# The last threshold of each search is decided by VectorE instead of GpSimd, in a two-step graph diffusion with nucleus masking

## What was changed

GpSimd now runs one level fewer in each tile (the ones before the last), records the threshold and the mass of each of them, and then raises `p_ready`. The last level's two sums still come from ScalarE. VectorE waits for them itself and makes the mass, and in step 0 the next threshold: four chained instructions on one column in step 0 and two in step 1, ahead of everything else of that tile's search. It then raises `point`, which GpSimd raised before.

```diff
--- before.py
+++ after.py
@@ -96,6 +96,7 @@
         return sum(LEVELS[v][w] for v in range(q + 1) for w in range(t % 3, T if v < q else t, 3))
 
     fill = {}
+    answers = {"count": 0}
     FEW_ROUNDS = 4
     MORE_ROUNDS = 24
     ALL_ROUNDS = -(-N // 8)
@@ -835,9 +836,9 @@
 
                 def level(j, e):
 
-                    if not j.inside(T) or e >= LEVELS[s][j.t]:
+                    if not j.inside(T) or e >= LEVELS[s][j.t] - 1:
                         return
-                    u, last, f = j.third, e == LEVELS[s][j.t] - 1, e - SUB
+                    u, last, f = j.third, e == LEVELS[s][j.t] - 2, e - SUB
                     if e == 0:
                         goal(j)
                     o, g, a = over[u], f + 1, e % 2
@@ -850,26 +851,22 @@
                     ch.add(nc.gpsimd.tensor_scalar(need, relu, enough, 2.0 if f < 0 else -2.0, ALU.subtract, ALU.mult))
                     pool.wait_ge(S3("sums")[u], answered)
                     ch.link(nc.gpsimd.tensor_scalar(total, sign, float(WSUB if f < 0 else N), t, ALU.add, ALU.mult))
-                    if f >= 0 and last:
-                        ch.add(nc.gpsimd.tensor_scalar(mass[u][:, 2 + f:3 + f], total, 0.5, relu, ALU.mult, ALU.add))
                     if f < 0:
                         ch.link(nc.gpsimd.tensor_scalar(choice, total, need, up - down if g < 0 else down - up, ALU.is_le, ALU.mult))
                     elif g < BISECTIONS[s]:
-                        ch.link(nc.gpsimd.tensor_scalar(choice, total, need, up - down if last else down - up, ALU.is_ge, ALU.mult))
+                        ch.link(nc.gpsimd.tensor_scalar(choice, total, need, down - up, ALU.is_ge, ALU.mult))
                     if g < 0:
                         ch.link(nc.gpsimd.tensor_scalar(rough_t[u][:, e + 1:e + 2], choice, down, t, ALU.add, ALU.mult))
-                    elif g < BISECTIONS[s] and last:
-                        ch.link(nc.gpsimd.tensor_scalar(thr[u][:, 2 + g:3 + g], choice, down, t, ALU.add, ALU.mult))
                     elif g < BISECTIONS[s]:
                         ch.link(nc.gpsimd.tensor_scalar(minus_t[u][:, g:g + 1], choice, -down, t, ALU.add, ALU.mult))
                     ch.wait()
                     pool.sem_inc(S3("point")[u], 1)
-                    if last:
-                        pool.sem_inc(S("p_ready"), 1)
-                    elif g >= 0:
+                    if g >= 0:
                         ch.link(nc.gpsimd.tensor_scalar(thr[u][:, 2 + g:3 + g], minus_t[u][:, g:g + 1], -1.0, None, ALU.mult))
                         if f >= 0:
                             ch.link(nc.gpsimd.tensor_scalar(mass[u][:, 2 + f:3 + f], total, 0.5, relu, ALU.mult, ALU.add))
+                    if last:
+                        pool.sem_inc(S("p_ready"), 1)
 
                 pool.wait_ge(S("search_consts"), 1)
                 ch = Chain(pool, f"step_levels_{s}")
@@ -1056,6 +1053,23 @@
                     last.then_inc(S("search_consts"), 1)
                     dve.wait_ge(S("search_consts"), 1)
 
+                def last_answer(i):
+
+                    u, e = i.third, LEVELS[s][i.t] - 1
+                    f, g, o, tg = e - SUB, e - SUB + 1, over[u], targets[u][:, :]
+                    t, m = thr[u][:, 2 + f:3 + f], mass[u][:, 2 + f:3 + f]
+                    last = Chain(dve, "step_last", base=answers["count"])
+                    dve.wait_ge(S3("sums")[u], levels_before(s, i.t) + e + 1)
+                    last.link(nc.vector.tensor_scalar(o[:, 4:5], o[:, 2 + e % 2:3 + e % 2], float(N), t, ALU.add, ALU.mult))
+                    last.link(nc.vector.tensor_scalar(m, o[:, 4:5], 0.5, o[:, e % 2:e % 2 + 1], ALU.mult, ALU.add))
+                    if g < BISECTIONS[s]:
+                        up, down = math.exp(MOVES[s][e]), math.exp(-MOVES[s][e])
+                        last.link(nc.vector.tensor_scalar(factor[:, :], m, tg, up - down, ALU.is_ge, ALU.mult))
+                        last.link(nc.vector.scalar_tensor_tensor(out=thr[u][:, 2 + g:3 + g], in0=factor[:, :], scalar=down, in1=t,
+                                                                 op0=ALU.add, op1=ALU.mult))
+                    answers["count"] += last.count
+                    dve.sem_inc(S3("point")[u], 1)
+
                 def search(i):
                     p, th, ms = pb[i.third][:, 0:N], thr[i.third], mass[i.third]
                     ch = Chain(dve, "step_search", base=i.t * links.get(s, 0) + sum(links[q] for q in range(s)) * T)
@@ -1065,6 +1079,8 @@
                         Chain(dve, "step_goal").link(nc.vector.tensor_scalar(tg, ms[:, 0:1], NUCLEUS, None, ALU.mult))
                         dve.sem_inc(S("p_ready"), 1)
                     dve.wait_ge(S("p_ready"), i.n + 1)
+                    if LEVELS[s][i.t] > 0:
+                        last_answer(i)
                     main = ch
                     AB = ACT_BISECTIONS[s]
                     if i.static and i.t == 0:
```

## The program it belongs to

```python
def _adj_from_feats(Xa, W1, W2, W3):
    logits = (Xa @ W1) @ W2 @ (Xa @ W3).T / TAU
    idx = jnp.argsort(-logits, axis=1)
    vals = jnp.take_along_axis(logits, idx, axis=1)
    csum = jnp.cumsum(jax.nn.softmax(vals, axis=1), axis=1)
    k_i = jnp.sum(csum < 0.9, axis=1) + 1            # entries kept in each row
    ...
    return jax.nn.softmax(jnp.where(keep, logits, -jnp.inf), axis=1)
...
for s in range(2):
    A = _adj_from_feats(Xa, W1, W2, W3)
    Xf, Xb, Xa = Rf @ Xf, Rb @ Xb, A @ Xa
    Z = Z + (Xf @ U1[s] + Xb @ U2[s] + Xa @ U3[s])
```

## Baseline

| | |
|---|---|
| time, median of 3 runs | 2160.16 us (2159.7 to 2162.64) |
| the profiled execution's own time | 2161.51 us |
| its span | 2159.8 us |
| VectorE (DVE) busy | 1911.5 us, 89% |
| TensorE (PE) busy | 1879.6 us, 87% |
| ScalarE (ACT) busy | 1681.3 us, 78% |
| GpSimd (POOL) busy | 945.7 us, 44% |
| DVE idle before L1077, step 0's fourth pass | 47.3 us in all, 45.2 of it put down to POOL's queue at L868 |
| DVE idle before L1091, step 1's bracket | 16.5 us over 25 tiles, put down to POOL's queue at L868 |

### Profiler output for the unedited kernel

The page is one execution under the profiler, slowest core; times in us unless marked ns, Lnnn a source line. Parts: engine busy times, 40 slices in busy tenths (PEclk is TensorE's granted clock), DMA queues, the critical chain, the costliest instruction groups (busy, mean ns, idle before and its releaser), DMA issues. The chain is left out here.

```text
span 2159.8 us, 32672 instructions
## 1 busy us (share of the span) xinstructions
PE 1879.6 (87%) x9866; PEld 1255.7 (58%) x9866; DVE 1911.5 (89%) x6117; ACT 1681.3 (78%) x1740; POOL 945.7 (44%) x1542
## 2 busy tenths in 40 slices
PE   3999765999999999999973999989998999899892
PEld 2565433666666666666641656565656666565662
DVE  7788888999999999999748999999999999999995
ACT  5444256999999999999626898999998998999840
POOL 2000054666666666666605344443444344434424
PEclk9999987999999999999996999999999999999996
DMA  7788330111111111111116010101010010101023
GB/s 263 294 317 312 119 131 20 34 55 51 56 56 40 49 55 51 56 56 50 40 64 220 1 45 23 45 23 45 23 44 24 26 42 23 45 23 45 22 95 122
DMA packets 65727, 167.62 MB, mean 78 GB/s; under 512 B 7037, under 2 KB 45307, under 8 KB 61947
## 3 DMA queue, kind: packets, MB, share of 16 engines
q1 hardware_dynamic: 65530, 165.43, 22.1%
HBM read 117.95 MB, written 47.45 MB: 77 GB/s over the span
## 5 line engine op out<-in xcount | busy, mean ns | idle before, releaser
L1474 PE MATMUL banks<-xa,pt 128*128 128x256 f32 x2704 | 642.7, 389 | 7.6 <-ACT pt L974 7.6
L1474 PEld LDWEIGHTS banks<-xa,pt 128*128 128x128 f32 x2704 | 507.7, 194 | 146.6 <-issue 71.3
L946 ACT ACTIVATE junk_a<-pb_all,minus_t 128x3327 f16<-128x3327 f32 x150 | 460.7, 3071 | 73.8 <-POOLq L866 71.6
L950 ACT ACTIVATE junk_a<-pb_all,minus_t 128x3327 f16<-128x3327 f32 x150 | 460.6, 3071 | 4.1
L1525 PE MATMUL banks<-region,at 128*128 128x512 f16 x2028 | 456.1, 380 | 0.0
L850 POOL TENSOR_SCALAR over<-over,target 128x1 f32<-128x1 f32 x150 | 219.3, 1462 | 269.8 <-ACT junk_a L946 267.3
L1525 PEld LDWEIGHTS banks<-region,at 128*128 128x128 f16 x2028 | 196.6, 98 | 218.0 <-issue 2.0
L1400 PE MATMUL banks<-keys,qs 64*128 64x512 f32 (+1 forms) x816 | 192.0, 568 | 91.7 <-DMA qs<-q_d 31.9
L974 ACT ACTIVATE pt<-banks 128x896 f32<-128x896 f32 x208 | 173.2, 859 | 75.1 <-PE banks L1466 74.2
L1266 DVE TENSOR_SCALAR_CACHE_REDUCE pb_all<-banks 128x1024 f32<-128x1024 f32 x260 | 209.2, 848 | 21.3 <-PE banks L1400 13.0
L1128 DVE MAX8 junk_v<-below 128x8 f32<-128x208 f32 (+1 forms) x624 | 222.4, 432 | 2.2
(11 more groups left out here) (224 smaller groups left out, 2835.0 us busy)
## 6 DMA issues: line engine op xcount, KB each, us to landing
at<-adjT_d SPq DMA_DIRECT2D x52, 832.0 KB, 4.8
region<-in_adj_dram SPq DMA_DIRECT2D x25, 1663.5 KB, 7.9
adjT_d<-at SPq DMA_DIRECT2D x26, 832.0 KB, 3.9
fb_d<-fb_sb SPq DMA_DIRECT2D x26, 256.0 KB, 2.0
region<-fb_d SPq DMA_DIRECT2D x2, 3328.0 KB, 19.2
y_d<-y_sb SPq DMA_DIRECT2D x50, 128.0 KB, 1.7
x_d<-pb_all SPq DMA_DIRECT2D x1, 3328.0 KB, 10.4
qs<-q_d SPq DMA_DIRECT2D x104, 32.0 KB, 4.1
```

The lines of the kernel that those rows point to most:

```text
L946: nc.scalar.activation(junk_a[:, 0:w], pb[u][:, 0:w], ACT.Relu, scale=sign, bias=t, accum_out=over[u][:, a:a + 1])\
L950: nc.scalar.activation(junk_a[:, 0:w], pb[u][:, 0:w], ACT.Sign, scale=sign, bias=t, accum_out=over[u][:, 2 + a:3 + a])\
L1474: last = nc.tensor.matmul(bank[4][:, 0:D], pt[sl][:, t * P:(t + 1) * P], xa[:, t0 + t, :], start=(t0 + t == 0), stop=(t0 + t == T - 1))
```

## Measured

Slower: a run takes 1.2% more time than it did.

The kernel after takes 2186.94 us (median of 4 runs, 2180.73 to 2190.06); the kernel before, beside it, 2159.93 us (2159.01 to 2162.64). The ratio is 1.0119, with a 95% interval of 1.0094 to 1.0145. The profiled execution took 2185.2 us, its span is 2183.5 us against 2159.8 us before, so 23.7 us are to be found in the two traces. The spread is wider than before, 9 us in place of 4 us.

A forecast was written before the change was run, and what follows sets the result against it. VectorE was taken to bound both steps. +17 us for step 0's four instructions, -4 us for step 1 and -1 us for the moved conversions summed to +12 us: about 2172 us, between 2157 and 2185 us.

The forecast's parts named there:

- the one forecast: Step 0, ahead of the fourth pass: four chained VectorE instructions add 0.7 us for each of 25 tiles, +17 us.
- a branch that would end before GpSimd does: Step 0, ahead of the fourth pass: if the branch ends a little before GpSimd, some 0.3 us is given back.
- The sign and the size of step 1: Step 1: without the wait for GpSimd the bracket starts 0.15 to 0.2 us earlier, -4 us over 25 tiles.
- the one that priced the moved conversions at -1 us: Step 0: GpSimd's conversions move ahead beside other small VectorE instructions and may disturb less or more, put at -1 us.
- slack: Both steps: ScalarE and TensorE keep one or two microseconds of spare time in each tile, while VectorE is busy nearly throughout.
- The strongest way to the other side: Step 0: short branch, GpSimd truly waited for, interpolation undisturbed; about 0.3 us gained per tile, about 2149 us; faster: 0.15.
- Its second condition: Step 0, for the 2149 us case: the moved conversions no longer slow VectorE's interpolation; no separate size given.

The follow-up runs named there:

- the six kernels in the table of the result: Kernel before; kernel after; before with only the four links (2187.68 us) or only moved conversions (2177.1 us); after with eight transposes (2170.05 us) or conversions held back (2177.7 us).

## Review

### Why the prediction was right in its direction and too low in its size

The prediction was 2172 us, 2157 to 2185 us, slower with a chance of 0.70. Measured was 2186.94 us against 2159.93 us: the direction was right, the loss of 27 us is more than twice the 12 us forecast, and the time lies above the range.

**The main cause is the one forecast, at a size that was too small: the four instructions that VectorE now makes ahead of the fourth pass, +20.0 us of the 27 us.** In step 0 the idle time between VectorE's read of the flag and the fourth pass is nearly all the read and the branch, not the wait for GpSimd to which the profile puts it down. With that wait gone it is still 1.46 us in the mean of 20 waits (29.1 us), against 1.61 us before (35.5 us in 22). It is not a wait for ScalarE's sums either: in a tile in the middle of step 0 they ended at 966.45 and VectorE went on at 969.01. The four chained instructions on one column, 1.05 us, come behind it, on the engine that is busy all the time. Over 22 tiles of step 0 the stretch grew by 20.0 us, 0.91 us a tile. With the four instructions alone in the kernel before, GpSimd's part untouched, it grew by 20.2 us and the kernel took 2187.7 us. The prediction had taken 0.7 us a tile: it reckoned 0.9 us for the four, which took 1.05 us, and gave back up to 0.3 us for a branch that would end before GpSimd does, where 0.15 us came back.

**The sign and the size of step 1 were right.** There the read and the branch lie under a subtraction of 2.54 us, the wait for GpSimd was real (0.66 us, gone afterwards), and two links let the bracket start earlier. The forecast was -4 us; the trace of the kernel after shows -3.0 us, and with the change in step 1 alone the kernel took 2157.75 us, 4 us less than the 2161.76 us of the kernel before beside it.

**The step that failed is the one that priced the moved conversions at -1 us; over 22 tiles they cost +8.7 us (-19.1, +17.5 and +10.3 us).** With GpSimd's last level gone, its conversions of the previous tile start about 9.5 us earlier against VectorE's work: 7.7 us ahead of the flag's read (959.73 against 967.40), where they came 1.8 us behind it (974.38 against 972.60). There they block other VectorE instructions. Over the 22 tiles the interpolation (the small instructions ahead of the interpolated pass) won 19.1 us and the ranking (those ahead of the masking pass) lost 17.5 us. The prediction said that the conversions may disturb less or more at their new place, but not what follows from that place. The ranking lies between VectorE's last copy of logits out of PSUM (a take) and the masked tile for which TensorE waits, the interpolation does not. So, together with the four instructions, TensorE's idle time grew from 1.05 to 1.97 us a tile. Behind 8 of the 21 waits that the timeline shows the granted clock fell to 0.66 of full speed in the mean of the next 5 us, behind none of the 22 before. Its logits came late, and VectorE's takes lost 10.3 us.

The fall is not the conversions' alone: with the four instructions alone in the kernel before, TensorE's idle time was 1.53 us and the clock fell behind 9 of 21 waits. But there VectorE came to the takes 1.1 us later in each tile, and they lost 1.9 us; in the changed kernel the faster interpolation took that room away. With 1 us of useless transposes in TensorE's idle time, the clock stayed full, the takes lost nothing, and the changed kernel took 2170.1 us. The same transposes in the kernel before changed nothing (2161.35 us against 2161.28 us), so what they win in the takes comes with the clock.

With the conversions alone moved, without the four instructions, the kernel took 2177.1 us, 15 us more than before; with the change made and the conversions held back behind VectorE's answer, it took 2177.7 us, 9 us less than the changed kernel. Part of what these two variants of the changed kernel win (4.1 us with the transposes, 3.3 us with the conversions held back) is a chance of timing in the last tile of step 0, where an instruction of GpSimd happened to miss a long pass of VectorE, and comes from neither the clock nor the conversions' place.

**The account of the 22 tiles** is then +20.0 us for the four instructions, -19.1 and +17.5 us for the exchange, +10.3 us for the takes: +28.7 us, against 28.6 us measured from flag to flag. The other tiles of step 0 win 1.8 us and step 1 wins 3.0 us, which leads to within 0.1 us of the 23.7 us between the two spans. The prediction's sum had +17 us, -1 us and -4 us in the place of +20.0 us, +8.7 us and -3.0 us. The prediction left out the clock altogether: it called TensorE's one or two microseconds of idle time slack, and did not ask what the clock does when they get longer. The strongest way to the other side that it named, a branch that is over about 1 us after the read, did not come: the smallest idle time there in the kernel after is 1.2 us. Its second condition, an interpolation free of GpSimd, did come and was taken away by the ranking.

The Trainium skill (TensorE: Matmul & The Clock Gate, What's actually happening) says that a clock gate sets the array's clock by how busy TensorE has lately been, with 1.2 GHz when it has been idle. The trace agrees, with 0.74 and 0.59 granted in the 4.8 us behind 2.2 us of idle time, though 9 of the 17 idle times of 1.7 us and more in the middle of step 0 of this kernel were followed by full clock. The Trainium skill (Advanced Engine Details and Errata, Control Flow Timing) gives about 0.11 us for a compare-and-branch; no run here takes the 1.5 us apart, and by that figure, as an estimate, the branch itself is less than a tenth of them.

### What to carry to other kernels

An idle time that the profile puts down to another engine's semaphore may have another floor under it; look for an occurrence where that engine was done long before (here the first tile with levels in step 0, where GpSimd was done 8 us early and VectorE was idle for 1.78 us), and price the change against that floor. Taking work from a helper engine moves the rest of its program too. Ask which instructions that will now run beside, and whether another engine waits for what comes behind these. Where TensorE idles for 1 us a tile and another 1 us is added, look at the granted clock behind the gaps; here it was 10.3 us of a loss of 27 us.

### What the runs showed that was not expected

The clock fell after idle times of 1.7 us to 2.35 us, and not after all of them: in the kernel after, one of 2.39 us was followed by full clock and one of 1.92 us by 0.66. In the middle of step 0 (390 to 1030 us) of the six kernels in the table of the result, no wait under 1.7 us was followed by a fall. What else decides it is open.

Two engines whose instructions miss each other by a few tenths of a microsecond can change a tile by 4 us: one instruction of GpSimd on one column took 0.29 us ahead of VectorE's masking pass and 3.68 us behind its start. That makes 4.1 us of what the changed kernel won by the transposes. The kernel before has the same collision in the same tile.

In step 0 VectorE's first instruction behind the branch started 1.3 to 1.7 us after the flag's read, in the same kernel and on the same path. With the conversions alone moved it was as little as 1.3 us although GpSimd was still waited for. Why it varies was not tried.
